# Gated layer: the score bias of each row and head is summed on VectorE from the normalised rows

## What was changed

Before, chunk `s` multiplied an fp32 copy of the transposed, relu'd rows (`hT_full`) with a column of weights for each head. After, VectorE takes the relu of the normalised rows in place (`rows_positive`), and forms each row's sum with each head's weight row by a multiply with a running sum (`row_products`: 4 heads for each of 4 row tiles, 256 elements each), with the constant as the sum's start. This is done in the third slot of each batch (n % 4 == 2), one row tile in each step, after the step's other work on VectorE. The chunk `s`, its bank, its addition and the copy `hT_full` are gone. In the preamble the weight rows, the same in all partitions, are made by 8 more matmuls.

```diff
@@ -939,7 +939,8 @@
         mix_sb = [sb(f"mix{i}", [P, HEADS * CT, DIM], F32R) for i in (HI, LO)]
         small_sb = [sb(f"small{i}", [P, 3, CT, DIM], F32R) for i in (HI, LO)]
         wh_bias = sb("wh_bias", [P, HEADS * DIM], F32)
-        s_weights = sb("s_weights", [P, CT, HEADS], F32)
+        s_rows = sb("s_rows", [P, HEADS, DIM], F32)
+        s_products = sb("s_products", [P, 2, DIM], F32)
         g_bias = sb("g_bias", [P, CT, HEADS], F32)
         s_bias = sb("s_bias", [P, HEADS], F32)
         half_gate_bias = sb("half_gate_bias", [P, CT], F32)
@@ -964,6 +965,8 @@
         var_eps_done = sem("var_eps_done")
         rstd_done = sem("rstd_done")
         normed_done = sem("normed_done")
+        positive = sem("positive")
+        s_done = sem("s_done")
 
         rows = "b (t p) c -> b p t c"
         x_src = x_in.rearrange(rows, p=P)
@@ -997,6 +1000,7 @@
             gw_hi = sem("gw_hi")
             gw_lo = sem("gw_lo")
             b_attn_b_made = sem("b_attn_b_made")
+            s_rows_done = sem("s_rows_done")
             vectors_done = sem("vectors_done")
             vectors_kept = sem("vectors_kept")
 
@@ -1059,11 +1063,16 @@
                         pe.wait_ge(aw_kept, CT * (h + 1))
                         for i in range(CT):
                             for t in range(CT):
-                                mm = nc.tensor.matmul(banks[:, h * CT + i, 0:GR], aw[:, t, h, i * P:(i + 1) * P],
-                                                      wb[:, t, h], start=(t == 0), stop=(t == CT - 1))
+                                mm = nc.tensor.matmul(banks[:, h * CT + i, 0:DIM], aw[:, t, h, i * P:(i + 1) * P],
+                                                      wb[:, t, h, 0:DIM], start=(t == 0), stop=(t == CT - 1))
                             mm.then_inc(gw_done, 1)
 
-                    pe.wait_ge(gw_lo, CT)
+                    pe.wait_ge(gw_lo, CT * HEADS)
+                    for h in range(HEADS):
+                        for t in range(CT):
+                            mm = nc.tensor.matmul(banks[:, 2 + h, 0:DIM], wb[:, t, h, DIM:GR].to_broadcast([P, P]),
+                                                  aw[:, t, h, 0:DIM], start=(t == 0), stop=(t == CT - 1))
+                    mm.then_inc(s_rows_done, 1)
                     for i in range(CT):
                         for h in range(HEADS):
                             for t in range(CT):
@@ -1113,16 +1122,16 @@
                         for i in range(CT):
                             bank = banks[:, h * CT + i]
                             dve.wait_ge(gw_hi, h * CT + i + 1)
-                            nc.vector.tensor_copy(s_weights[:, i, h:h + 1], bank[:, DIM:GR])
                             nc.vector.tensor_tensor(gw_sb[LO][:, i, h], bank[:, 0:DIM], exact(gw_sb[HI][:, i, h]), ALU.subtract).then_inc(gw_lo, 1)
+                    dve.wait_ge(s_rows_done, 1)
+                    nc.vector.tensor_copy(s_rows[:], banks[:, 2:2 + HEADS, 0:DIM]).then_inc(vectors_kept, 1)
                     dve.wait_ge(vectors_done, 1)
                     nc.vector.tensor_copy(g_bias[:].rearrange("p i h -> p (i h)"), banks[:, 0, 0:CT * HEADS])
                     nc.vector.tensor_copy(s_bias[:], banks[:, 1, 0:HEADS]).then_inc(vectors_kept, 1)
                     make_rest_lo(dve)
-                    dve.wait_ge(vectors_kept, 1)
-
-
-        hT_full = sb("hT_full", [P, CT, ROWS], F32)
+                    dve.wait_ge(vectors_kept, 2)
+
+
         hT = [sb(f"hT{i}", [P, PER_LOOP, CT, ROWS], F32R) for i in (HI, LO)]
         s_sb = sb("s_sb", [P, PER_LOOP, RT, HEADS], F32)
         gT = [sb(f"gT{i}", [P, 2, CT, ROWS], F32R) for i in (HI, LO)]
@@ -1173,7 +1182,7 @@
         def side_work(n):
             b, s = n // HEADS, n % HEADS
             if n == -1:
-                at = [[("h", 0, 0), ("h", 1, 0), ("s", 0, 0), ("g", 0, 0), ("g", 1, 0), ("g", 0, 1), ("g", 1, 1),
+                at = [[("h", 0, 0), ("h", 1, 0), ("g", 0, 0), ("g", 1, 0), ("g", 0, 1), ("g", 1, 1),
                        ("w", 0, 0), ("w", 1, 0)], [], [], []]
             else:
                 at = [[("g", 0, n + 2), ("g", 1, n + 2)], [("w", 0, n + 1)], [("w", 1, n + 1)], []]
@@ -1183,7 +1192,7 @@
                 elif s == 1:
                     at[1] += [("h", 0, b + 1)]
                     at[2] += [("h", 1, b + 1)]
-                    at[3] += [("s", 0, b + 1), ("back", 0, b - 1)]
+                    at[3] += [("back", 0, b - 1)]
                 elif s == 2:
                     at[1] += [("back", 1, b - 1)]
                     at[2] += [("hf", 0, b)]
@@ -1209,7 +1218,7 @@
             at = next(i for i, (_, c) in enumerate(chunks) if c == (kind, part, n))
             return sum(x[0] in kinds for _, x in chunks[:at + 1])
 
-        ALL = ("h", "s", "g", "w", "gate", "back", "hf")
+        ALL = ("h", "g", "w", "gate", "back", "hf")
         BY_ACT = ("h", "g", "w", "gate", "hf")
 
         def per_loop(kinds):
@@ -1381,6 +1390,24 @@
                                                        rstd[:, q:q + 1], ALU.subtract, ALU.mult)
                     step.then_inc(normed_done, 1)
 
+                def rows_positive(it, b):
+
+                    dve.wait_ge(normed_done, times(it, PER_LOOP, b + 1))
+                    nc.vector.tensor_scalar(normed_x[:], normed_x[:], 0.0, None, ALU.max).then_inc(positive, 1)
+
+                def row_products(it, b, q):
+
+                    if q == 0:
+                        dve.wait_ge(positive, times(it, PER_LOOP, b + 1))
+                    for h in range(HEADS):
+                        if h % 2 == 0 and b + q + h > 0:
+                            dve.wait_ge(s_done, times(it, PER_LOOP * RT * 2, (b * RT + q) * 2 + h // 2))
+                        step = nc.vector.tensor_tensor_reduce(
+                            s_products[:, h % 2], normed_x[:, q], s_rows[:, h], 1.0, s_bias[:, h:h + 1], ALU.mult, ALU.add,
+                            s_sb[:, b % PER_LOOP, q, h:h + 1])
+                        if h % 2 == 1:
+                            step.then_inc(s_done, 1)
+
                 def side(it, n, c):
 
                     kind, part, to = c
@@ -1389,15 +1416,9 @@
                     acted = times(it, per_loop(BY_ACT), before(BY_ACT, n, c) + 1)
                     if kind == "h":
                         dve.wait_ge(front_act, acted)
-                        nc.vector.tensor_scalar(hT_full[:, part], bank, 0.0, None, ALU.max)
                         nc.vector.scalar_tensor_tensor(hT[LO][:, to % PER_LOOP, part], bank, 0.0,
                                                        exact(hT[HI][:, to % PER_LOOP, part]),
                                                        ALU.max, ALU.subtract).then_inc(front_read, 1)
-                    elif kind == "s":
-                        dve.wait_ge(front_done, done)
-                        nc.vector.tensor_tensor(
-                            s_sb[:, to % PER_LOOP], bank[:, 0:RT * HEADS].rearrange("p (t h) -> p t h", t=RT),
-                            s_bias[:].unsqueeze(1).to_broadcast([P, RT, HEADS]), ALU.add).then_inc(front_read, 1)
                     elif kind == "g":
                         dve.wait_ge(front_act, acted)
                         nc.vector.scalar_tensor_tensor(
@@ -1444,6 +1465,7 @@
                     p, h = parity(n), n % HEADS
                     if h == 0 and t == 0:
                         dve.wait_ge(adj_loaded[p], times(it, 16, n // HEADS // PER_LOOP * 16 + 16))
+                        dve.wait_ge(s_done, times(it, PER_LOOP * RT * 2, RT * 2 * (n // HEADS + 1)))
                     if n > 0:
 
                         dve.wait_ge(tanh_lo, times(it, SLOTS * RT, (n - 1) * RT + t + 1))
@@ -1476,8 +1498,19 @@
                             mix_gate(it, n // HEADS - 1)
                         for c in work[t] if t else []:
                             side(it, n, c)
-
-                for c in side_work(-1)[0]:
+                        if n % HEADS == 2 and exists(n + HEADS - 2):
+                            if t == 0:
+                                rows_positive(it, n // HEADS + 1)
+                            row_products(it, n // HEADS + 1, t)
+
+                first = side_work(-1)[0]
+                for c in first[0:CT]:
+                    side(0, -1, c)
+                rows_positive(0, 0)
+                for q in range(RT):
+                    side(0, -1, first[CT + q])
+                    row_products(0, 0, q)
+                for c in first[CT + RT:]:
                     side(0, -1, c)
                 for t in range(RT):
                     mask_scores(0, 0, t)
@@ -1510,13 +1543,6 @@
                             pe.wait_ge(normed_done, times(it, PER_LOOP, to + 1))
                         for q in range(RT):
                             mm = nc.tensor.transpose(bank[:, q * P:(q + 1) * P], normed_x[:, q, at], ident[:])
-                    elif kind == "s":
-
```

(5 more changed lines are left out.)

## What the kernel has to compute

```python
h = jnp.maximum(_layernorm(x, axis=-1), 0.0)
Wh = jnp.einsum('bni,hoi->bhno', h, W) + bW[None, :, None, :]      # 16 batches, 4 heads
e = jnp.einsum('bhno,hop->bhnp', Wh, attn)
scores = jnp.einsum('bhnp,bhmp->bhnm', e, Wh)                      # 512 x 512 for each head
A_mat = jnp.tanh(jnp.where(adj[:, None, :, :], scores, 0.0))
hp = jax.nn.relu(jnp.einsum('bhnm,bhmo->bhno', A_mat, Wh))
cat = jnp.transpose(hp, (0, 2, 1, 3)).reshape(hp.shape[0], hp.shape[2], -1)
ha = cat @ A_w.T
hf = h @ fc_w.T
coeff = jax.nn.sigmoid(hf @ g1_w.T + ha @ g2_w.T + gbias)
x = x + hf * coeff + ha * (1.0 - coeff)
```

## The kernel as it stood

| what | value |
|---|---|
| median of 3 runs (range) | 3872.01 us (3869.09 to 3872.37) |
| the profiled execution's own time | 3870.57 us |
| its span, by the profile | 3868.9 us |
| TensorE matmul, busy over the whole span | 95% |
| 1931 to 3088 us of the span, inside the gated layer | TensorE busy 1156.4 of 1157.0 us, VectorE 543.8, ScalarE 513.7, GpSimd 444.1 |
| granted TensorE clock in that stretch | 1.00 |
| matmuls of the chunk `s` (L1518), whole layer | 256 records, median 253 ns |
| the same line's weight loads | 256 records, median 192 ns |

### Its profile

One profiled execution on the slowest core, in us unless ns is written; L12 is line 12 of the kernel. 1 busy time (PEld: TensorE's weight loads), 2 busy tenths in 40 slices (PEclk: granted clock), 3 DMA queues, 4 the chain that ended last, 5 costly groups with the idle time before them and its releaser, 6 DMA issues. The chain is left out here.

```text
span 3868.9 us, 62170 instructions
## 1 busy us (share of the span) xinstructions
PE 3657.0 (95%) x21540; PEld 3000.1 (78%) x21540; DVE 2514.9 (65%) x5812; ACT 2562.1 (66%) x5267; POOL 2235.3 (58%) x2321
## 2 busy tenths in 40 slices
PE   7999995999999999997999999999999996999998
PEld 5777773777778787776888888888888885777776
DVE  6888874887887878773444444444444443888886
ACT  6888883888888888882444444444444442888887
POOL 6777765787777867752333333333333333777775
PEclk9999997999999999997999999999999998999999
DMA  2111112000001010002000000000000001111110
GB/s 65 58 58 39 58 34 75 23 26 29 25 25 34 25 34 20 12 17 90 9 20 20 20 20 25 27 26 20 20 20 20 20 12 59 36 45 53 58 50 33
DMA packets 143252, 131.52 MB, mean 34 GB/s; under 512 B 6256, under 2 KB 141552, under 8 KB 142960
## 3 DMA queue, kind: packets, MB, share of 16 engines
q1 hardware_dynamic: 142960, 127.56, 10.2%
HBM read 93.99 MB, written 33.55 MB: 33 GB/s over the span
## 5 line engine op out<-in xcount | busy, mean ns | idle before, releaser
L415 POOL TENSOR_SCALAR L_probs<-L_probs,L_row_recip 128x512 f32<-128x512 f32 x1024 | 696.7, 695 | 341.4 <-DVE L_row_recip L662 337.2
L521 ACT ACTIVATE L_probs<-L_probs,L_row_shift 128x512 f32<-128x512 f32 x1024 | 738.6, 721 | 122.5 <-DVE L_row_shift L653 122.5
L1288 POOL TENSOR_TENSOR L_a<-L_a_full,L_a 128x512 fp32r<-128x512 f32 x256 | 335.3, 1310 | 818.1 <-ACT L_a_full L1337 817.9
L669 DVE TENSOR_TENSOR L_pT<-L_pT_ps,L_pT 128x512 fp32r<-128x512 f32 x1024 | 698.8, 683 | 83.1 <-ACT L_pT L531 72.4
L653 DVE CUSTOM_DVE_ANT_0 L_probs<-L_scores_ps,L_mask 128x512 f32<-128x512 f32 x1024 | 653.8, 686 | 50.2 <-PE L_scores_ps L831 50.2
L868 PE MATMUL L_oT_ps<-L_pT,L_v_sb 128*128 128x512 f32 x2048 | 663.4, 426 | 10.0 <-ACT L_oT_part L506 10.0
L531 ACT ACTIVATE L_pT<-L_pT_ps 128x512 fp32r<-128x512 f32 x1024 | 608.5, 595 | 61.0 <-PE L_pT_ps L851 56.0
L1335 ACT ACTIVATE L_a<-L_a_full 128x512 fp32r<-128x512 f32 x256 | 161.9, 632 | 665.8 <-DVE L_a_full L1451 665.6
L851 PE MATMUL L_pT_ps<-L_ident,L_probs 128*128 128x128 f32 x4096 | 588.8, 276 | 10.5 <-POOL L_probs L415 10.5
L851 PEld LDWEIGHTS L_pT_ps<-L_ident,L_probs 128*128 128x128 f32 x4096 | 468.6, 141 | 145.0 <-issue 68.9
L831 PE MATMUL L_scores_ps<-L_kT,L_qT 64*128 64x512 f32 x3072 | 441.9, 413 | 69.2 <-DVE L_hT L601 35.5
(11 more groups left out here) (148 smaller groups left out, 5943.4 us busy)
## 6 DMA issues: line engine op xcount, KB each, us to landing
L_x_sb<-x SPq DMA_DIRECT2D x64, 512.0 KB, 4.0
L_res<-x SPq DMA_DIRECT2D x64, 512.0 KB, 3.9
x<-L_res SPq DMA_DIRECT2D x48, 512.0 KB, 3.0
L_adj_sb<-adj SPq DMA_DIRECT2D x48, 256.0 KB, 5.0
out<-L_res SPq DMA_DIRECT2D x16, 512.0 KB, 3.0
L_adj_sb<-adj_t SPq DMA_DIRECT2D x16, 256.0 KB, 4.2
L_probs<-L_qkv SPq DMA_DIRECT2D x2, 768.0 KB, 7.3
L_probs<-L_qkv SPq DMA_DIRECT2D x1, 1536.0 KB, 8.6
```

What stands on the lines that cost most here:

```text
L415: nc.gpsimd.tensor_scalar(part, part, row_recip[:, h % 4, q:q + 1], 1.0, ALU.mult, ALU.mult,).then_inc(probs_ready, 1)
L521: nc.scalar.activation(part, part, ACT.Exp, bias=row_shift[:, h % 4, q:q + 1], scale=-1.0, accum_out=row_sum[:, h % 4, q:q + 1],).then_inc ...
L669: nc.vector.tensor_tensor(pT[LO][:, i % RING], pT_ps[:, i % BANKS], exact(pT[HI][:, i % RING]), ALU.subtract).then_inc(pT_lo, 1)
L1288: nc.gpsimd.tensor_tensor(a_sb[LO][:, t], a_full[:, t], exact(a_sb[HI][:, t]), ALU.subtract).then_inc(tanh_lo, 1)
```

## A guess before measuring

The prediction took TensorE to bound the gated layer, unless VectorE became late for it. It summed 3872 - 23 (chunk s removed) + 3 (preamble) + 24 (wait for hpT) = 3876 us, range 3848 to 3896.

## Measured

The edit saved 0.51% of the run time.

| kernel | runs | median us | ratio to the kernel before, 95% interval |
|---|---|---|---|
| before | 6 | 3871.78 | |
| after | 6 | 3850.68 | 0.9949, 0.9936 to 0.9962 |

The change makes the program 21.1 us faster. Of the profiled executions, the span went from 3868.9 to 3850.8 us. The gated layer alone, taken from its first matmul to the first matmul of the layer behind it, went from 1516.2 to 1496.7 us in the two traces, 19.4 us less; the attention layer behind it took 583 and 582 us.

A forecast was written before the change was run, and what follows sets the result against it.

The forecast's parts named there:

- The gain on TensorE: Gated layer, TensorE's queue: chunk s removed, 2.0 us less 0.45 us bank wait, 1.55 us for each of 15 batches, 23 us.
- The preamble and the first batch: Preamble: 8 added matmuls 3.6 us, about 1.3 us until the last gw is read, some 2 us back; net +3 us.
- The wait behind hpT: Third slot: VectorE's products make hpT about 3.7 us late against 2.1 us slack; TensorE waits 1.6 us a batch, 24 us.
- the price that the forecast put on a group: Third slot, VectorE: each step's four products of 256 elements, with a sum to write out and waits, take 1.9 us.
- What the sum put at nothing: Places of tiles in SBUF: the forecast had no term for them in 3872 - 23 + 3 + 24.
- The other side that it named: Third slot: products fit VectorE's idle stretches, hpT stays inside its slack, 23 us stay, 3852 us; faster by over 0.2%: 0.32.

## Looking back

### Why the prediction was wrong

The forecast was 3876 us, little more than no change; measured were 3850.68 us, 21.1 us (0.5%) faster than before. The main cause is the one that the forecast named as its gain: the score-bias matmuls are out of the queue of TensorE, which has no gap in this layer. They held it, with a short wait ahead of them, for 2.0 us in each of 15 batches, 30 us in all. About 20 us of that came back as two waits of TensorE for VectorE, and some 6 to 10 us more were won by something that the forecast had not thought of, the places of tiles in SBUF. So two steps of the forecast failed: it put the larger of the two waits at 24 us, and 15.3 us were measured, and it put the places of tiles at nothing.

**The gain on TensorE: right.** Forecast were 2.0 us less 0.45 us that a later chunk should wait for its bank, 1.55 us a batch. With tiles at equal addresses the traces show 2.03 less 0.33 us, 1.70 a batch or 25.5 us.

**The preamble and the first batch: 2.3 us too high.** Net 3 us more were forecast. The eight new matmuls took 3.72 us and the preamble grew by 3.6 us, but the first batch gave back 3.0 us, so 0.7 us were left; forecast were 4.9 us more and some 2 us back.

**The wait behind hpT: the mechanism was right, its size was off.** This is the first step that failed. Forecast was that products with both operands in SBUF stand still while GpSimd runs, that hpT, the low part of the head's output which stands behind two groups of four products, comes 3.7 us late, that 2.1 us of slack take most of it, and that TensorE waits 1.6 us a batch, 24 us. The trace shows just that chain: a product takes 0.48 us alone and 1.50 us beside GpSimd. But hpT came 2.9 us late (its end lay 0.72 us behind the start of TensorE's g chunks before, 3.65 after), and the wait was 1.0 us, 15.3 us in all. The second group makes 1.9 us of the lateness, the price that the forecast put on a group, although it met a GpSimd operation that was nearly over (its first product took 0.67 us instead of 0.48): with that group alone moved behind hpT, hpT ended 1.73 us behind the start of the g chunks. What was mis-sized is the first group. It held VectorE for 3.2 us, 1.3 of them beside GpSimd, but only 1.0 us reached hpT, because before the change VectorE had waited 1.91 us there for TensorE's scores, and the products fill that wait first. A lateness of 1.0 us alone lies inside the slack. With the products left out the kernel took 3833.3 us, and with all of them kept but one row tile's moved behind hpT 3833.8 us: VectorE's new work costs 17 us where the change puts it, the wait making 15.3 of them, and next to nothing when the products of that one row tile come a few microseconds later.

The Trainium skill states the rule behind it (SBUF — State Buffer, section "Who interferes with whom"): a VectorE instruction with two SBUF inputs contends with a GpSimd instruction that reads SBUF, and whoever comes second is blocked until the other has finished. The trace agrees, with 1.50 us for a product that takes 0.48 us alone, and with 1.48 us for a GpSimd subtraction that takes 1.30 us.

**What the sum put at nothing: the other matmuls keep their pace only if their operands keep their places.** This is the second step that failed. The change shifts hT and every tile behind it by 2,016 bytes. The old kernel with an unused tile of 2,016 bytes, and nothing else changed, took 3863.3 us against 3868.9 us in the same session, and its w matmuls, which make a head's values and whose stationary operand is the tile hT of transposed rows, started 113.9 ns apart instead of 119.3, as after the change. The new kernel with 32 bytes more took 3858.3 us, and they were at 119.3 ns again. So this part of the gain, 10 us in the traces of the layer and 5.6 us by the runs, belongs to the addresses and not to the work. It can't be had more exactly from these runs: by the runs the old kernel at the new addresses and the new kernel are 12.6 us apart (3863.3 and 3850.7 us, from two sessions), by the traces of the layer 9.2 us.

**The sum as measured.** For the work: 25.5 less, 0.7 more and 15.3 more give 9.5 us less, where the layer at equal addresses shows 1505.9 less 1496.7, or 9.2 us. With the 10.2 us of places it is the 19.4 us by which the layer became shorter. The forecast had 23 less, 3 more and 24 more: the 9 us by which the wait was oversized and the 10 us of places make most of the 25 us between 3876 and 3851; the preamble's 2.3 us and the 2.5 us by which the gain was larger make nearly all of the rest. The other side that it named, hpT inside its slack and 3852 us, has nearly the right time by luck: the wait that it denies was there, and the places of tiles made up for it.

### What to carry to other kernels

Work that moves from a full engine to one that is half idle costs nothing if it stands behind what the full engine waits for next, or if its delay stays inside the slack: here the products of one row tile in four made a cost of 17 us ahead of one operation and almost none behind it. Time that an engine already spends waiting takes up part of the new work, so follow a delay through those waits instead of adding up groups. When a VectorE operation reads both inputs from SBUF, count what GpSimd does in those microseconds, and where in its operation it will be met. Before a change of a few tenths of a per cent is put down to the work, run the old kernel with its tiles at the new addresses.

### What the runs showed of the hardware that was not expected

The pace of matmuls depends on where their operands lie in SBUF: moving tiles, and nothing else, took the w matmuls from 119.3 to 113.9 ns. These are mean times from start to start in ns, inside the gated layer and without those that waited, of matmuls that are the same in all four kernels; hT's first byte in a partition stands in the head.

| group | before, 111,584 | before + 32 bytes, 111,616 | after, 113,600 | after + 32 bytes, 113,632 |
|---|---|---|---|---|
| w chunks (stationary hT), 256 columns | 119.3 | 119.9 | 113.9 | 119.3 |
| g chunks (moving hT), 512 columns | 233.6 | 232.9 | 229.9 | 233.6 |
| `mix_head` (moving hpT), 512 columns | 232.4 | 227.9 | 232.2 | 232.5 |
| `times_wh` (moving a), 512 columns | 229.3 | 229.1 | 231.0 | 229.5 |

The kernel before at the addresses of after has 113.9, 229.5, 232.2 and 230.9. None of these places is best for all groups, and multiples of 64 bytes are not the rule, since the second and the third column both have them. Which places suit, and why, stays open: no further ones were tried.

The sum's output is an instruction of its own: behind each product of 0.48 us the trace has a read of the accumulator of 0.08 us, and from one product to the next 0.41 us pass, or 0.53 us where VectorE waits for its own products ahead.
